# A CIN tower for recommendation: the last dense layers by halves of the rows, and some work put in another order

**Profile.** How to read it: one execution, slowest core, us unless ns; L and a number is a source line. 1 busy time by engine, 2 the same in 40 slices (tenths; PEclk the granted TensorE clock), 3 DMA queues, 4 the chain that set the end, 5 groups by cost and what they waited for, 6 DMA issues and landing times.

```text
span 334.1 us, 5005 instructions; the slowest of 8 cores (329.4 to 334.1 us)
## 1 busy us (share of the span) xinstructions
PE 313.6 (94%) x1318; PEld 234.0 (70%) x1318; DVE 286.4 (86%) x758; ACT 238.1 (71%) x844; POOL 189.8 (57%) x204
## 2 busy tenths in 40 slices
PE   8978899798999899999989998999989998999997
PEld 3655778576667577777767776777767775778765
DVE  3559998899979968999989988998899988999962
ACT  1345656778468767978878888778887888878930
POOL 6848566655655897978686886787343520111110
PEclk9999999799999999999999999999999999999997
DMA  7444324015028004100410033000500000000000
GB/s 186 116 139 85 70 37 81 5 27 154 6 59 254 19 5 131 47 4 5 117 60 6 3 81 95 4 6 22 154 2 2 0 2 0 0 2 2 0 0 0
DMA packets 14209, 16.59 MB, mean 50 GB/s; under 512 B 4057, under 2 KB 9290, under 8 KB 14181
## 3 DMA queue, kind: packets, MB, share of 16 engines
q1 hardware_dynamic: 11301, 15.59, 16.8%
q0 software_dynamic: 2880, 0.69, 3.0%
HBM read 15.00 MB, written 1.26 MB: 49 GB/s over the span
## 4 chain that ended last, share of the span: by engine, by line
PE 68%; POOL 7%; ACT 7%; DVE 6%; issue 6%; DMA 3%; SPq 2%; DVEq 0%; ACTq 0%; POOLq 0%
PE ps L890 18%; PE ps L894 17%; PE ps L891 16%; PE ps L802 9%; POOL emb L443 5%; ACT ps L579 5%; DVE lanes L692 2%; DVE lanes L680 2%; PE ps L839 2%; SPq L393 1%; DMA fac<-fields 1%; POOL pair L461 1%; PE ps L814 1%; DMA fields<-emb 1%; ACT x1h L524 1%
## 5 line engine op out<-in xcount | busy, mean ns | idle before, releaser
L579 ACT ACTIVATE ps<-ps,x 128x128 f32<-128x128 f32 x760 | 209.3, 364 | 64.4 <-PE ps L894 53.6
L890 PE MATMUL ps<-w2h,x1h 128*128 128x512 f32 (+1 forms) x320 | 146.0, 456 | 9.7 <-DVE lanes L692 6.7
L692 DVE TENSOR_TENSOR lanes<-ps,lanes 128x512 f32<-128x512 f32 x190 | 129.8, 683 | 12.0 <-ACT ps L579 6.3
L894 PE MATMUL ps<-w2h,x1l 128*128 128x512 f32 (+1 forms) x320 | 124.4, 389 | 0.9 <-DVE x1l L629 0.9
L891 PE MATMUL ps<-w2l,x1h 128*128 128x512 f32 (+1 forms) x320 | 124.0, 387 | 0.0
L443 POOL DMA_INDIRECT emb<-table,rows x90 | 94.9, 1055 | 35.2 <-issue 19.9
L680 DVE SCALAR_TENSOR_TENSOR lanes<-ps,x,lanes 128x128 f32<-128x128 f32 x360 | 101.2, 341 | 7.3 <-PE ps L894 6.7
L890 PEld LDWEIGHTS ps<-w2h,x1h 128*128 128x128 f32 x320 | 60.4, 189 | 35.0 <-DVE lanes L692 13.5
L891 PEld LDWEIGHTS ps<-w2l,x1h 128*128 128x128 f32 x320 | 60.6, 189 | 15.7 <-issue 7.7
L894 PEld LDWEIGHTS ps<-w2h,x1l 128*128 128x128 f32 x320 | 60.3, 189 | 14.1 <-DVE x1l L629 1.5
L474 POOL TENSOR_TENSOR lanes<-lanes 128x256 f32<-128x256 f32 x31 | 22.8, 734 | 81.8 <-DVE lanes L692 80.8
(11 more groups left out here) (60 smaller groups left out, 125.2 us busy)
## 6 DMA issues: line engine op xcount, KB each, us to landing
fac<-fields SPq DMA_DIRECT2D x30, 234.0 KB
w2f<-w SPq DMA_DIRECT2D x4, 512.0 KB
fac<-fields SPq DMA_DIRECT2D x15, 117.0 KB
emb<-table,rows POOLq DMA_INDIRECT x90
fields<-emb SPq DMA_DIRECT2D x18, 53.6 KB
wt1s<-wt SPq DMA_DIRECT2D x1, 512.0 KB
wt2s<-wt SPq DMA_DIRECT2D x1, 512.0 KB
flat<-fields SPq DMA_DIRECT2D x6, 78.0 KB
```

What stands on the lines that cost most here:

```text
L579: act.activation(lane, lane, ACT.Copy, scale=x0[:, t, m:m + 1]).then_inc(scaled, 1)
L692: dve.tensor_tensor(own, bank(s), own, ALU.add).then_inc(added, 1)
L890: pe.matmul(dst, hi, w2h[:, w], start=True, stop=False)
L894: pe.matmul(dst, lo, w2h[:, w], start=False, stop=True).then_inc(bank_full, 1)
```

**Timings so far.**

- median of 3 runs: 338.27 us (336.34 to 339.91)
- the profiled execution: 335.87 us, span of its slowest core 334.1 us
- spans of the eight cores: 329.4 to 334.1 us
- TensorE matmul busy: 313.6 us, 94%
- VectorE busy: 286.4 us, 86%
- ScalarE busy: 238.1 us, 71%
- GpSimd busy: 189.8 us, 57%
- chain that ended last: 68% TensorE, 7% GpSimd, 7% ScalarE, 6% VectorE

**Reference program.**

```python
e = stack([tbl_f[ids[:, f]] for f in range(39)], axis=1)              # (2048, 39, 16)
x1 = relu(einsum('bhd,bmd,shm->bsd', e, e, W1) + b1[None, :, None])   # (2048, 128, 16)
x2 = relu(einsum('bhd,bmd,shm->bsd', x1, e, W2) + b2[None, :, None])
z = concatenate([x1.sum(-1), x2.sum(-1)], axis=-1)                    # (2048, 256)
h = maximum(concatenate([z, dense_ctx], axis=1) @ W_top1 + b_top1, 0) # 272 -> 512
h = maximum(h @ W_top2 + b_top2, 0)                                   # 512 -> 256
y = h @ W_top3                                                        # 256 -> 1
```

**Change tried.**

- The first dense layer is done for the first 128 rows and for the last 128 rows apart, each half in PSUM banks of its own. For the first half, all of what x1 and the dense features give is put into four slots of the last periods (before: two of four blocks of units in slots, with all rows).
- The second layer has the units on the partitions and 128 rows as columns. Its first half of the rows is done before the last columns of the first layer. Bias and relu are one instruction of ScalarE (for one block of VectorE), so the product that brought in the bias is gone. The last product is two matmuls for each half, straight into a row, and the row is copied in halves.
- The dense features, with the row of ones for the bias, are padded with zeros from 17 to 128 rows, as are the weights. One load of weights is gone.
- Chunk 5 and those behind it: x1's low half and the sum over the dimension are taken one addition later on VectorE. Chunks 3 and 4: VectorE multiplies the pairs earlier in the slots. At the start the low half of W2's fourth piece comes ahead of the first split of x1. In one period two gathers fewer are issued, in the three behind it more.

```diff
 BLOCKS = 4
-H1_BANK = [X1, (NS - 6) % RING]
-H2_BANK = [(NS - 3) % RING, (NS - 4) % RING]
-Y_BANK = (NS - 5) % RING
+H1_BANK = [[X1] * 4, [(NS - 6) % RING] * 2 + [(NS - 5) % RING] * 2]
+H2_BANK = [[(NS - 3) % RING] * 2, [(NS - 4) % RING, (NS - 2) % RING]]
+Y_BANK = [(NS - 1) % RING, X1]
...
+AHEAD_MULTIPLY_AT = [-8, -4, 0, 4, 8, 13, 18]
 FIRST_ORDER, FIRST_AT = [0, 1, 2, 3, 4, 5, 6], [6, 10, 14, 18, 22, 26, 30]
...
-LAYER1_AT = [SLOT0[NT - 3] + 2, SLOT0[NT - 2] + 2]
+LAYER1_AT = [SLOT0[NT - 3] + 2, SLOT0[NT - 3] + 5, SLOT0[NT - 2] + 2, SLOT0[NT - 2] + 5]
...
         for e in range(KT):
-            plan("multiply", NEXT_MULTIPLY_AT[e] if q == 0 else at(MULTIPLY_AT[e]), (q + 1, e))
+            plan("multiply", NEXT_MULTIPLY_AT[e] if q == 0 else at((MULTIPLY_AT if q == 1 else AHEAD_MULTIPLY_AT)[e]), (q + 1, e))
     else:
...
     plan("relu_x1", ats[-1] + 1, q + 1)
-    plan("split_x1", ats[-1] + 1, q + 1)
+    plan("split_x1", ats[-1] + (1 if q + 1 < FIRST else 2), q + 1)
...
 EARLY_GATHERS = 12
-PER_PERIOD = [4] + [5] * 7 + [4, 3, 2, 2] * 6
+PER_PERIOD = [4] + [5] * 7 + [2, 3, 3, 3] + [4, 3, 2, 2] * 5
...
                 if q == WHOLE:
-                    sp.dma_start(wt1s[:, 0:2, :], wt1[0:2 * P, :].rearrange("(k p) n -> p k n", p=P)).then_inc(mlp_in, 16)
-                    sp.dma_start(wt1s[0:DN, 2, :], wt1[2 * P:2 * P + DN, :]).then_inc(mlp_in, 16)
+                    sp.dma_start(wt1s[:, :, :], wt1.rearrange("(k p) n -> p k n", p=P)).then_inc(mlp_in, 16)
                     sp.dma_start(wt2s[:, :, :], wt2.rearrange("(k p) n -> p k n", p=P)).then_inc(mlp_in, 16)
-                    sp.dma_start(wt3s[:, :], wt3.rearrange("n a -> a n").broadcast_to([MR, H2])).then_inc(mlp_in, 16)
+                    sp.dma_start(wt3s[:, :], wt3).then_inc(mlp_in, 16)
                     sp.dma_start(bt2s[:, :], bt2).then_inc(mlp_in, 16)
                     sp.dma_start(dts[:, :], dense_t).then_inc(mlp_in, 16)
-            sp.wait_ge(y_row_set, 1)
+            sp.wait_ge(y_row_set, NM)
             sp.dma_start(out.rearrange("b a -> a b"), y_row[:, :]).then_inc(y_out, 16)
...
-            def relu_h1():
-                act.wait_ge(h1_sum, 1)
-                act.activation(h1[:, 0:N1 // 2, :], ps[:, H1_BANK[0], :].rearrange("p (i b) -> p i b", i=N1 // 2),
-                               ACT.Relu).then_inc(h1_set, 1)
+            def relu_h1(k):
+                n = N1 if k == 0 else N1 // 2
+                act.wait_ge(h1_sum, k + 1)
+                act.activation(h1[:, 0:n, k * MR:(k + 1) * MR],
+                               ps[:, H1_BANK[k][0], 0:n * MR].rearrange("p (i b) -> p i b", i=n), ACT.Relu).then_inc(h1_set, 1)
+            def relu_h2(k, o):
+                act.wait_ge(h2_sum, 1 if k == 0 else 2)
+                act.activation(h2[:, o, k * MR:(k + 1) * MR], ps[:, H2_BANK[k][o], o * MR:(o + 1) * MR], ACT.Relu,
+                               bias=bt2s[:, o:o + 1]).then_inc(h2_set, 1)
...
                     relu_x2(t)
-            relu_h1()
+            relu_h1(0)
+            for o in range(N2):
+                relu_h2(0, o)
+            relu_h1(1)
+            relu_h2(1, 0)
...
-            def score(k):
-                dve.wait_ge(h2_sum, k + 1)
-                dve.scalar_tensor_tensor(out=h2[:, k, :], in0=ps[:, H2_BANK[k], 0:H2], scalar=0.0, in1=wt3s[:, :], op0=ALU.max,
-                                         op1=ALU.mult, accum_out=y[:, k:k + 1]).then_inc(y_set, 1)
-            def copy_row():
-                dve.wait_ge(y_turned, NM)
-                dve.tensor_copy(y_row[:, :], ps[0:1, Y_BANK, 0:ROWS_PER_CORE]).then_inc(y_row_set, 1)
+            def relu_h2(k, o):
+                dve.wait_ge(h2_sum, 3)
+                dve.tensor_scalar(h2[:, o, k * MR:(k + 1) * MR], ps[:, H2_BANK[k][o], o * MR:(o + 1) * MR], bt2s[:, o:o + 1], 0.0,
+                                  ALU.add, ALU.max).then_inc(h2_rest_set, 1)
+            def copy_row(k):
+                dve.wait_ge(y_sum, k + 1)
+                dve.tensor_copy(y_row[:, k * MR:(k + 1) * MR], ps[0:1, Y_BANK[k], 0:MR]).then_inc(y_row_set, 1)
...
             low_w2(EARLY_PIECES)
+            for i in range(EARLY_PIECES + 1, PIECES - 1):
+                low_w2(i)
             split_x1(0)
             sum_x1(0)
-            for i in range(EARLY_PIECES + 1, PIECES - 1):
-                low_w2(i)
             dve.wait_ge(b2_in, 16)
...
-            dve.wait_ge(h1_sum, 2)
-            half = ps[:, H1_BANK[1], :].rearrange("p (i b) -> p i b", i=N1 // 2)
-            dve.tensor_scalar(h1[:, N1 // 2:N1, :], half, 0.0, None, ALU.max).then_inc(h1_rest_set, 1)
-            for k in range(NM):
-                score(k)
-            copy_row()
+            dve.wait_ge(h1_sum, 3)
+            half = ps[:, H1_BANK[1][-1], N1 // 2 * MR:N1 * MR].rearrange("p (i b) -> p i b", i=N1 // 2)
+            dve.tensor_scalar(h1[:, N1 // 2:N1, MR:2 * MR], half, 0.0, None, ALU.max).then_inc(h1_rest_set, 1)
+            copy_row(0)
+            relu_h2(1, 1)
+            copy_row(1)
...
-            def first_layer(m):
-                at = m % 2 * ROWS_PER_CORE
-                return ps[:, H1_BANK[m // 2], at:at + ROWS_PER_CORE]
-            def layer1_z1(m):
-                pe.matmul(first_layer(m), wt1s[:, 0, m * P:(m + 1) * P], z1t[:, :], start=(m % 2 == 0), stop=False)
-                pe.matmul(first_layer(m), wt1s[0:DN, 2, m * P:(m + 1) * P], dts[:, :], start=False, stop=False)
-            def layer1_z2(m, r0, r1):
-                last = m % 2 == 1 and r1 == ROWS_PER_CORE
-                mm = pe.matmul(first_layer(m)[:, r0:r1], wt1s[:, 1, m * P:(m + 1) * P], z2t[:, r0:r1], start=False, stop=last)
+            def layer1_z1(k, m):
+                dst = ps[:, H1_BANK[k][m], m * MR:(m + 1) * MR]
+                first = m == 0 or H1_BANK[k][m] != H1_BANK[k][m - 1]
+                pe.matmul(dst, wt1s[:, 0, m * P:(m + 1) * P], z1t[:, k * MR:(k + 1) * MR], start=first, stop=False)
+                pe.matmul(dst, wt1s[:, 2, m * P:(m + 1) * P], dts[:, k * MR:(k + 1) * MR], start=False, stop=False)
+            def layer1_z2(k, m, r0, r1):
+                last = r1 == (k + 1) * MR and (m == N1 - 1 or H1_BANK[k][m] != H1_BANK[k][m + 1])
+                dst = ps[:, H1_BANK[k][m], m * MR + r0 - k * MR:m * MR + r1 - k * MR]
+                mm = pe.matmul(dst, wt1s[:, 1, m * P:(m + 1) * P], z2t[:, r0:r1], start=False, stop=last)
                 if last:
...
-            def layer2_bias(k):
-                pe.matmul(ps[:, H2_BANK[k], 0:H2], dts[0:1, 0:MR], bt2s[:, :], start=True, stop=False)
-            def layer2(k, i):
-                mm = pe.matmul(ps[:, H2_BANK[k], 0:H2], h1[:, i, k * MR:(k + 1) * MR], wt2s[:, i, :], start=False,
-                               stop=(i == N1 - 1))
-                if i == N1 - 1:
+            def layer2(k, o):
+                for i in range(N1):
+                    if k == 1 and i == N1 // 2:
+                        pe.wait_ge(h1_rest_set, 1)
+                    mm = pe.matmul(ps[:, H2_BANK[k][o], o * MR:(o + 1) * MR], wt2s[:, i, o * P:(o + 1) * P],
+                                   h1[:, i, k * MR:(k + 1) * MR], start=(i == 0), stop=(i == N1 - 1))
+                if k == 1 or o == N2 - 1:
                     mm.then_inc(h2_sum, 1)
-            def turn_y(k):
-                pe.wait_ge(y_set, k + 1)
-                pe.matmul(ps[0:1, Y_BANK, k * MR:(k + 1) * MR], y[:, k:k + 1], ident[:, :], start=True,
-                          stop=True).then_inc(y_turned, 1)
+            def score(k):
+                for o in range(N2):
+                    if k == 1 and o == 1:
+                        pe.wait_ge(h2_rest_set, 1)
+                    else:
+                        pe.wait_ge(h2_set, k * N2 + o + 1)
+                    mm = pe.matmul(ps[0:1, Y_BANK[k], 0:MR], wt3s[:, o:o + 1], h2[:, o, k * MR:(k + 1) * MR], start=(o == 0),
+                                   stop=(o == N2 - 1))
+                mm.then_inc(y_sum, 1)
...
                         pe.wait_ge(z1_set, NQ)
-                    layer1_z1(m)
-            wait_consumed(NS - 6)
-            for m in range(len(LAYER1_AT), N1):
-                layer1_z1(m)
+                    layer1_z1(0, m)
...
             for m in range(N1):
-                layer1_z2(m, 0, KNOWN)
+                layer1_z2(0, m, 0, MR)
+            wait_consumed(NS - 5)
+            for m in range(N1):
+                layer1_z1(1, m)
+            for m in range(N1):
+                layer1_z2(1, m, MR, KNOWN)
             *others, last = due("sum_x2", NS)
...
                 sum_x2(t, turns)
-            wait_consumed(NS - 5)
+            pe.wait_ge(h1_set, 1)
+            wait_consumed(NS - 3)
+            layer2(0, 0)
             sum_x2(last, turns)
-            for k, s in enumerate((NS - 3, NS - 4)):
-                wait_consumed(s)
-                layer2_bias(k)
+            layer2(0, 1)
             pe.wait_ge(z2_set, 2)
             for m in range(N1):
```

(49 more changed lines are left out.)

**Estimate beforehand.** TensorE, busy 94% of the span, was taken to bound the kernel. The end at minus 0.9 and the body at minus 2.2 summed to minus 3.1 us, giving 335.2 us, range 332.4 to 337.9.

**Effect.** Change in run time: -1.6%.

The changed kernel takes 332.41 us, median of 17 runs, and the kernel before, taken again beside it, 339.54 us (17 runs). The ratio is 0.984, with a 95% interval of 0.981 to 0.987: 1.6% or 5.4 us faster (0.016 x 339.54). The spans of the eight cores in the profiled execution are 323.7 to 330.3 us, against 329.4 to 334.1 us before; their means are 327.2 and 332.2 us.

A forecast was written before the change was run, and what follows sets the result against it.

The forecast's parts named there:

- The end: Behind the last bank: halved second layer, bias passes gone, short passes added; summed to minus 0.9 us.
- TensorE's short passes: In the dense end: each short pass was taken to cost 0.57/4 = 0.14 us.
- The 40 passes: Between last bank and last sum over x2: 5.7 us replacing 4.1 of work and 0.4 of idling, plus 1.2 us.
- The passes put behind that sum: First half's eight layer 2 passes and four of the last product, 1.7 us, less bias passes, 1.06: plus 0.6.
- the second layer was halved at half clock: Behind the last product: 16 passes of 128 columns for 16 of 256 taking 5.42 us; half, minus 2.7 us.
- the padding: Ahead of the last sum over x2: padding saves gaps in the dense passes, 0.62 us for two.
- The split: Later chunks: one addition fills most of VectorE's 5.3 us wait for x1's high half; VectorE not the bound; minus 0.5.
- The pairs: Chunks multiplying earlier: of TensorE's 3.6 us waiting for VectorE's pairs, 1.0 us is taken back.
- The gathers' order gives nothing: In the body: the changed order of the gathers was put at no gain.
- The start: A low half of W2 fills VectorE's wait for x1's high half where TensorE waits for VectorE: minus 0.7 us.
- The rival: First-half passes take 0.2 us each, clock falls earlier, later split delays next chunk: 341 us; slower by over 1%: 0.06.

**Why the prediction was right in direction and range, and short in size.**

The forecast was 335.2 us, 0.9% faster, from a sum of minus 3.1 us; measured were 332.41 us and minus 1.6%, 5.4 us. "Faster by over 1%" had a chance of 0.45, a little less than "within 1%". The time lies at the very edge of the range, whose low end is 332.4 us, and it lies inside by luck: two things that the sum put too low are partly hidden by one that it put at nothing. With the old order of the gathers put back alone, the changed kernel took 331.19 us, below the range.

The main causes of the gain: **the new dense end gives 3.4 us, and VectorE's split of x1, one addition later, 2.5 us** (3.7 us in four chunks, less 1.2 us that it costs in chunk 5); the earlier pairs give about 2 us, of which 1.2 at full clock, and the later gathers take 2.3 us back. That makes 5.6 us; less 0.6 us by which the stretch ahead of the 2nd split came out longer, it is the 5.0 us between the means of the spans. "The end" is here the stretch from TensorE's last bank product to the last instruction.

- *The end was forecast at minus 0.9 and measured minus 3.4 us.* With the dense part alone the kernel took 0.990 of the time, and from the last bank to the last instruction all eight cores needed 12.4 us, where the kernel before needed 15.8 in the mean. This step was sized wrongly, in three terms. First, TensorE's short passes were taken at 0.14 us each; those of 128 columns take 0.11 to 0.12 (eight in 0.89 or 0.99 us). The 40 passes that now lie between the last bank and the last sum over x2 so take 4.7 us, where the old work and its idle time took 4.6: plus 0.1 in place of plus 1.2. The passes put behind that sum, ahead of the second layer that ends the kernel, cost nothing net where 0.6 was forecast: from the start of the sum to that layer it is 2.6 us after (322.98 to 325.57, core 7) and 2.7 before (323.04 to 325.70, core 3).
- Second, *the second layer was halved at half clock*. The 5.42 us that were halved to 2.7 hold a stretch at a granted clock of 0.55. At full clock those 16 passes take 3.73 us, and the 16 short ones 2.00: minus 1.7 by less work. All terms at full clock make 14.3 - 12.4 = 1.9 us.
- Third, *the clock itself was not a term*. In the kernel before it fell to half, for 3.4 to 6.8 us, in the end of six cores of eight, at a mean price of 15.8 - 14.3 = 1.5 us; in the new end it fell on none of 24 cores in three profiled kernels. The Trainium skill's page "TensorE: Matmul & The Clock Gate", section "What's actually happening", names two levels for this clock, 4/8 and 8/8; the trace agrees, with 0.50 and 1.00. What the new end needs for that was tried: with 17 dense rows in it in place of 128 the clock fell on four cores of eight and the end grew by 1.4 us at full clock (and the stretch ahead of it by 0.9 us); with the first half's second layer behind the last columns it fell on six, and the end grew by 2.0 us at full clock. The old end with padding alone lost the clock on all eight cores, and with its idle time filled as well on six. So neither part does it alone; the prediction had counted the padding as small gaps only.
- *The split was forecast at minus 0.5, on the ground that VectorE isn't the bound in the later chunks; this step failed.* With the split alone, the stretch from the 7th split to the last bank is 144.3 us for 148.0, and three of the later chunks take 34.6 us in place of 35.6. VectorE stood still for ScalarE's high half at each such split. The timeline before, core 6:

```profile
273.80 0.69 DVE L629 TENSOR_TENSOR x1l<-ps,x1h 128x512 fp32r<-128x512 f32 x1 [1.31 <-ACT x1h L524]
```

  and after, core 6:

```profile
271.11 0.68 DVE L707 TENSOR_TENSOR lanes<-ps,lanes 128x512 f32<-128x512 f32 x1
272.51 0.69 DVE L644 TENSOR_TENSOR x1l<-ps,x1h 128x512 fp32r<-128x512 f32 x1 [0.71 <-ACT x1h L528]
```

  With six banks in the ring, that standstill reached TensorE. Waits of core 4 before, over one chunk (204 to 239 us):

```profile
DVE x1l L629 <- ACT x1h L524: 1.3, 1, 1.3
...
PE ps L890 <- DVE lanes L692: 1.2, 1, 1.2
```

  An engine with 86% busy set the pace at that one place, and the 1.2 us of TensorE are about the 1.0 us that such a chunk gains. In chunk 5, though, the high half is there in time; the addition put ahead waited 1.17 us for ScalarE there, TensorE 0.93 us for VectorE behind it, and the split alone made this chunk's work 1.2 us longer.
- *The pairs, forecast at minus 1.0, were about right.* They were not run alone; adding them to the split takes the stretch from the 2nd to the 5th split from 60.7 to 58.6 us in the mean. Part of that is the clock: on the shortest cores, all at full clock, it is 59.3 and 58.0 us, so about 1.2 of the 2.1 us are the work's.
- *"The gathers' order gives nothing" failed: it costs 2.3 us.* With fewer gathers in period 8, chunk 6's come in later, its fields land later, GpSimd waits 4 to 6 us for them and TensorE 2.9 to 4.6 us for GpSimd. Two waits of TensorE, of 1.7 and 0.9 us, are gone in return, and on seven of eight cores the clock falls to half beside the new wait; the one core at full clock shows 70.8 us for 69.5 from the 5th to the 7th split. With the old order put back the new wait is gone and this stretch takes 69.9 us in place of 72.2. In the total it shows as 331.2 against 332.4 us, inside the intervals.
- *The start, where a low half of W2 put ahead of the first split was forecast at minus 0.7, shows nothing*: 23.3 us to the first split against 22.9, with cores from 21.7 to 24.8, and 16.5 against 16.3 to the second. It was not run alone; the kernel with the dense part alone, whose start is the old one, has 23.2 and 17.0, so such differences come without it.
- *The rival, slower passes and an earlier fall of the clock at 341 us*, did not come: in the end the clock went the other way.

What makes the clock fall in the end stays open. In the old end it also stayed up on seven cores of eight when pairs and split were changed far ahead of it, and on five of eight with the split changed alone, so what comes before the end may have a share.

**What to carry to other kernels.**

Before a duration is halved or moved, read the granted clock over it on every core: on the slowest core of the kernel before, the second layer took 5.4 us of which 1.7 were clock, and two other cores showed the full-clock price. A wait of an engine that is far from full still costs its whole length when the ring of buffers between it and the bottleneck is short; look for the same wait once in every round, and for the bottleneck's own wait beside it. A combined change is worth taking apart by cutting the span at marks that every version has: here one part cost 2.3 us, hidden in a good total. Take marks that the change does not itself move, and look at the cores at full clock beside the mean.

**What the runs showed of the hardware.**

- Alternating matmuls with 17 and with 128 rows of contraction took 0.42 us for a step of two passes, 0.22 with all at 128: zeros were cheaper than the switch. The Trainium skill's page "TensorEngine Tiling (Array Packing)", section "Key Properties", says that changing the tiling mode, not just the tile, drains TensorE; the 0.20 us fit it, though no run shows the mode itself.
- The granted clock fell with TensorE nearly always at work: on core 4 before it was busy 2.58 of 3.00 us ahead of the fall and idle for no more than 0.42 us at a time between the last bank and the fall. On core 0 of the kernel with filled idle time it was busy 3.40 of 4.00 us, and the clock still fell.
- In the middle of the kernel the fall went with idle time. In the three profiled kernels with the later gathers TensorE stood idle for 2.7 to 4.6 us at 129 to 139 us, and on 22 of their 24 cores the granted clock fell to half for 3.4 or 6.8 us, within that idle time or up to 1.5 us behind it.
